# A graph-network stack: scaling the next group's rows before the present group's last two additions

## The diff under test

VectorE calls `messages` for the next group after the sixth of a group's eight additions (`g == G - 3`, with G = 8), ahead of the last two. The first group of a stage gets a call before the loop. No operation is added or dropped.

```diff
@@ -1848,7 +1848,6 @@
                 def sums_round(i, last_round):
                     for j in range(RING):
 
-                        messages(i, j)
                         columns = destinations(mybir.EngineType.DVE, at_agg, D + ZW, i, j)
                         for g in range(G):
                             n = i * (RING * G) + ((before_s * RING + j) * G + g + 1)
@@ -1866,10 +1865,17 @@
                                     scores(i, j + 2)
                                 elif not last_round:
                                     scores(i + 1, j - 2)
+                            if g == G - 3:
+
+                                if j < RING - 1:
+                                    messages(i, j + 1)
+                                elif not last_round:
+                                    messages(i + 1, 0)
                         tell(group_done[j])
 
                 scores(0, 0)
                 scores(0, 1)
+                messages(0, 0)
                 for i in steps.rounds(dve_, ROUNDS - 1, RING * 4):
                     sums_round(i, False)
                 sums_round(ROUNDS - 1, True)
```

## The computation

```python
for l in range(L):                                   # L = 3
    ht = jnp.einsum('nd,rdo->nro', h, W_rel[l])
    msg = ht[src, etype]
    h_rel = jax.ops.segment_sum(msg, dst, num_segments=n)
    h_rel = h_rel + h @ W_loop[l] + b_rel[l]
    z = (h @ W_gat[l]).reshape(n, H, DH)
    el = jnp.sum(z * attn_l[l], axis=-1)
    er = jnp.sum(z * attn_r[l], axis=-1)
    e = jax.nn.leaky_relu(el[src] + er[dst], 0.2)
    m = jax.ops.segment_max(e, dst, num_segments=n)
    ex = jnp.exp(e - m[dst])
    denom = jax.ops.segment_sum(ex, dst, num_segments=n)
    alpha = ex / denom[dst]
    h_gat = jax.ops.segment_sum(alpha[:, :, None] * z[src], dst, num_segments=n)
    ...
```

## The kernel as it stood

| what | value |
|---|---|
| median of three runs | 5306.15 us |
| profiled execution | 5296.74 us, span 5294.9 us |
| busy share of the span: PE, DVE, ACT, POOL | 69%, 56%, 29%, 36% |
| granted TensorE clock, mean over the span | 0.871 |
| granted TensorE clock in three stretches of the Sums stages | 0.75, 0.79, 0.77 |
| POOL's wait for `group_done` (DVEq L1276), by stage: total, longest | 25.2, 8.0; 19.1, 8.0; 21.7, 6.8 us |

### Profiler output for the unedited kernel

The page is one execution under the profiler, slowest core; times in us unless marked ns, Lnnn a source line. Parts: engine busy times, 40 slices in busy tenths (PEclk is TensorE's granted clock), DMA queues, the critical chain, the costliest instruction groups (busy, mean ns, idle before and its releaser), DMA issues.

```text
span 5294.9 us, 80375 instructions
## 1 busy us (share of the span) xinstructions
PE 3679.4 (69%) x22704; PEld 2414.9 (46%) x22705; DVE 2972.5 (56%) x4931; ACT 1551.7 (29%) x3116; POOL 1894.3 (36%) x1920
## 2 busy tenths in 40 slices
PE   6995107888887689686666668666667856666796
PEld 5664105555544344444444454444445444444343
DVE  7778957777678433565444456544445644444202
ACT  0110002566500222253333334333333523333000
POOL 4778870000000000003777700477760067774000
PEclk9999978999999889798777789777779977777898
DMA  2000011455554778396434429634444943343684
GB/s 55 3 3 2 2 13 56 128 147 156 141 201 152 251 275 295 140 369 246 116 115 116 107 111 363 225 114 117 116 96 191 376 150 115 115 116 72 210 263 159
DMA packets 374631, 793.97 MB, mean 150 GB/s; under 512 B 57811, under 2 KB 224561, under 8 KB 359474
## 3 DMA queue, kind: packets, MB, share of 16 engines
q1 hardware_dynamic: 279281, 585.75, 32.3%
q0 software_dynamic: 72704, 164.92, 12.4%
q10 hardware_dynamic: 22464, 40.90, 2.0%
HBM read 501.27 MB, written 289.67 MB: 149 GB/s over the span
## 4 chain that ended last, share of the span: by engine, by line
PE 42%; DVE 25%; issue 11%; POOL 10%; DMA 6%; DVEq 2%; ACT 2%; POOLq 0%; ACTq 0%; SPq 0%
PE ps L1253 15%; POOL records L647 9%; PE ps L1060 9%; PE ps L1109 8%; DVE agg L1860 6%; DVE ring L1845 4%; DMA member<-source_d 2%; PE ps L1156 2%; PE ps L1166 2%; DMA scatter_d<-agg 2%; DVE agg L1737 1%; PE ps L1229 1%; DVE member L1539 1%; DVE agg L1534 1%; DVE edge_rank L1536 1%
## 5 line engine op out<-in xcount | busy, mean ns | idle before, releaser
L1253 PE MATMUL ps<-ring,onehot 128*128 128x260 f32 x2496 | 1100.8, 573 | 636.4 <-DVEq L1276 633.0
L694 POOL DMA_INDIRECT ring<-relation_rows,index x1248 | 1262.8, 1012 | 465.9 <-issue 361.2
L1860 DVE TENSOR_TENSOR agg<-agg,ps 128x260 f32 x1248 | 530.2, 425 | 798.9 <-PE ps L1253 659.1
L676 POOL COPY index<-rel_row 128x8 uint32 (+1 forms) x159 | 51.9, 327 | 2276.5 <-DMA relation_rows<-ring 2275.4
L1253 PEld LDWEIGHTS ps<-ring,onehot 128*128 128x128 f32 x2496 | 521.9, 258 | 662.0 <-issue 651.5
L647 POOL DMA_INDIRECT records<-put_rec,index x400 | 547.9, 1370 | 152.5 <-issue 107.7
L1229 PEld LDWEIGHTS ps<-er_top,member 128*128 128x128 bf16 x3744 | 345.9, 116 | 369.4 <-issue 218.9
L1109 PE MATMUL ps<-ring,hT 128*128 128x512 f32 (+1 forms) x1010 | 425.3, 571 | 76.0 <-DVEq L1276 76.0
L868 ACT ACTIVATE onehot<-lane,minus_local 128x128 f32<-128x128 f32 x1248 | 381.4, 388 | 328.4 <-DVEq L1276 327.9
L1060 PE MATMUL ps<-ring,onehot 128*128 128x256 f32 x1392 | 348.9, 395 | 73.1 <-issue 39.3
L1229 PE MATMUL ps<-er_top,member 128*128 x3744 | 313.6, 176 | 50.6 <-DVEq L1276 46.1
(11 more groups left out here) (356 smaller groups left out, 5520.5 us busy)
## 6 DMA issues: line engine op xcount, KB each, us to landing
relation_rows<-ring SPq DMA_DIRECT2D x78, 2048.0 KB, 7.7
adjacency<-agg SPq DMA_DIRECT2D x600, 128.0 KB, 1.9
ring<-adjacency SPq DMA_DIRECT2D x90, 832.0 KB, 4.8
ring<-adjacency SPq DMA_DIRECT2D x90, 768.0 KB, 5.1
member<-source_d SPq DMA_DIRECT2D x156, 256.0 KB, 4.2
onehot<-scatter_d SPq DMA_DIRECT2D x39, 1024.0 KB, 9.4
member<-member_d SPq DMA_DIRECT2D x156, 256.0 KB
agg<-adjacency SPq DMA_DIRECT2D x35, 832.0 KB, 4.7
```

The lines of the kernel that those rows point to most:

```text
L694: nc.gpsimd.indirect_dma_start(out=ring[j][:, g, 0:width], out_offset=None, in_=table, in_offset=bass.IndirectOffsetOnAxis(ap=index[j][:, ...
L1253: nc.tensor.matmul(slot_ps, onehot[k][:, g, :], ring[j][:, g, :], start=True, stop=True).then_inc(z_sum, 1)
L1860: v.tensor_tensor(at, at, msg_ps[g % MSG_SLOTS], ALU.add).then_inc(z_added, 1)
```

## Expected

VectorE and TensorE taking turns were taken as the limit, GpSimd's gathers close behind. GpSimd's waits 46 plus tail 48 less later first groups 5 gave 89 us, taken as 86 for remaining waits: 5220 us, range 5190 to 5262.

## Measured

The edit saved 2.9% of the run time.

The kernel takes 5146.93 us after the change (5144.98 to 5152.92, 4 runs) against 5308.17 us before (5287.71 to 5315.2, 4 runs). The ratio is 0.971, with a 95% interval of 0.9697 to 0.9723: 161 us less, where 86 were forecast (from 5306 to 5220). (These two medians make 0.970; 5146.93 us against the 5301.14 us of the kernel before in the 15 runs of the experiments make 0.971.) The profiled execution has a span of 5143.1 us against 5294.9.

A forecast was written before the change was run, and what follows sets the result against it.

The forecast's parts named there:

- the loop of VectorE and TensorE was the limit, and the gathers the next one: Sums stages: VectorE and TensorE take turns at 10.92 us a group; GpSimd's gathers need 10.1 us plus index staging.
- the loop shrinks by about 2 us, to about 9: Sums stages: with scaling out from between groups, VectorE's loop shrinks about 2 us per group, to about 9 us.
- GpSimd waits only 69.0 us in all, so that about 46 can come back: GpSimd's waits for group ends, 69.0 us, less the stages' three first waits (8.0, 8.0, 6.8): about 46 us back.
- The tail: Last gather's start to last addition in each Sums stage: 29 us shrinks, giving 16 us a stage, 48 us in all.
- The first groups end later: First group of each Sums stage ends about 1.7 us later, costing 5 us in all.
- The other side, a later group end that GpSimd would wait for: Early scaling only delays group ends by 1.7 us, GpSimd's 45 waits grow: 77 us more, 5383 us; slower 0.03.

## Review

### Why the forecast had the sign and the mechanism, and half the size

**The main cause.** Before the change VectorE and TensorE took turns, and nothing else set the pace of the Sums stages: with six gathers a group instead of eight the kernel before took 5301.74 us, against 5301.14 with eight, ratio 1.0002. The change lets TensorE start on the next group beside the last two additions. With the scaling in its new place but TensorE told of it only after the eighth addition, the kernel took 5277.24 us, ratio 0.9951, against 0.971 with the whole change: 2.4 of the 2.9 points hang on that head start. The mean period of a group, from its first addition to the next group's, falls from 11.3 us to 10.3 (groups 9 to 46 of each stage). That mean has two parts. In the first twelve groups of a stage, while rows still lie ready in the ring, VectorE and TensorE go at 9.3 to 9.8 us a group. From the 25th group on they wait for rows and go at 10.4, the pace of the gathers (10.4), which then are the limit.

**That the loop of VectorE and TensorE was the limit, and the gathers the next one: held.** After the change VectorE waits for gathered rows, 139.9 us put down to them, and with six gathers a group instead of eight the changed kernel took 5059.61 us, 88 us less.

**That the loop shrinks by about 2 us, to about 9: too much, without effect on the sum.** With six gathers the additions of a stage span 482 to 512 us, 9.3 to 9.9 us a group, against 576 to 581 us, 11.1 to 11.2 us, before the change. Over groups 9 to 46 it is 9.4 to 10.05 us against 11.3. The forecast took the scaling as gone from the loop. It is still in it, ahead of the seventh addition: in the six-gather run's trace that addition starts 2.03 us behind the sixth, on average, instead of 0.26, while TensorE starts 3.15 us sooner against the last addition's end. The net is 1.4 us. As the gathers hold the period at 10.4 once the ring's lead is used up, this miss should have cost little; no run isolates it.

**That GpSimd waits only 69.0 us in all, so that about 46 can come back: the step that failed.** 112.3 us came back in GpSimd's account (gathers, the idle time ahead of them, index copies), 1780.6 us before and 1668.3 after. The 69.0 us were the idle time that the trace puts down to group ends, 45 times (25.2, 22.1 and 21.7 us by stage; the 19.1 us in the table of the profile before are of a stretch that ends before the second stage does). That label fell by 40.1 us, close to the forecast's 41 (46 less 5 for the longer first waits). But it names only part of the waits. From the first Sums stage of the kernel before:

```profile
2536.84 0.98 DVE L1860 TENSOR_TENSOR agg<-agg,ps 128x260 f32 x2 [0.26 <-DVE agg L1860]
...
2538.86 1.48 POOL L694 DMA_INDIRECT ring<-relation_rows,index  x1 [1.73 <-DVEq L1276]
...
2548.23 0.98 DVE L1860 TENSOR_TENSOR agg<-agg,ps 128x260 f32 x2 [0.26 <-DVE agg L1860]
...
2550.24 1.56 POOL L694 DMA_INDIRECT ring<-relation_rows,index  x1 [0.91 <-POOL index L676]
```

Both gathers start 1.03 to 1.04 us behind the end of a group's last addition (2537.82 and 2549.21), but only the first wait is put down to the group's end; the second goes by the name of the index copy. Apart from the first four groups of each stage, 104 of 144 groups begin their gathers 1.02 to 1.04 us behind the end of the group that held their buffer, and after the change 3 do. So before the change GpSimd waited for group ends in most groups, and not 45 times. The other 72 of the 112.3 us stood in the same rows under other names: 24.1 as "issue", 13.9 as the index copy, 19.9 in longer index copies and 14.4 in longer gathers.

A copy of 0.20 us and eight gathers of 0.946 us with gaps of 0.30 make 10.2 us a group, and 11.3 were taken. The forecast had nearly this pace of GpSimd, but beside it one group's period of 10.92 us, below the mean of 11.3, and it sized the gain by the label and not by the difference. So about 1 us a group, some 156 us in all and the tail included, was there to win; the forecast's sum of 89 us is 0.57 us a group.

**The tail: right in kind, 48 us forecast, 36.0 measured.** From the last gather's start to the last addition's, the three stages take 27.8, 30.8 and 29.4 us before and 17.6, 17.2 and 17.2 us after. The forecast had 13 us for what is left behind the last gather. Together, 112.3 + 36.0 = 148.3 of the 151.8 us between the two profiled spans.

**The first groups end later: held.** The one long wait of each stage, while the ring fills, grew from 8.0, 8.0 and 6.8 us to 10.1, 10.0 and 8.6, by 1.8 to 2.1 us where 1.7 were forecast.

**The other side, a later group end that GpSimd would wait for: fell.** Its labelled waits for group ends went from 45 to 4. A buffer is refilled four groups later, and the loop that got faster brings the group's end forward by more than the scaling delays it: in 135 of the 144 groups the first gather now starts more than 3 us behind the end of the group that held its buffer.

**The clock is not the cause.** In 400 us stretches inside the three Sums stages the granted clock was 0.76, 0.77 and 0.76 before, and 0.77, 0.76 and 0.79 after. (Of the three stretches in the table of the profile before, the one at 0.79 starts at 3270 us, ahead of the second stage's gathers.)

### What to carry to other kernels

When the limit moves from one loop to another engine, work out that engine's own pace from its undisturbed durations and gaps, and subtract it from the present period. The sum of its labelled waits came out far too small here, as waiting also stood under "issue" and under the index copy, and in stretched instructions. How far behind the event it needs each group of work begins shows a wait that no label names. Work that is pulled ahead on the same engine is not gone: it delays what stands behind it, and the gain is what the other engine can do in that time.

### What the runs showed of the hardware that was not expected

VectorE's scaling holds GpSimd up, as a lock would. The timeline of the kernel before, in the first Sums stage:

```profile
2582.02 1.22 DVE L1845 TENSOR_TENSOR ring<-ring,score 128x1024 f32<-128x1024 f32 x1
2582.22 1.06 POOL L676 COPY index<-rel_row 128x8 uint32 x1
...
2593.20 0.20 POOL L676 COPY index<-rel_row 128x8 uint32 x1
...
2593.48 1.22 DVE L1845 TENSOR_TENSOR ring<-ring,score 128x1024 f32<-128x1024 f32 x1
2593.97 1.56 POOL L694 DMA_INDIRECT ring<-relation_rows,index  x1 [0.57 <-issue]
```

A copy that starts inside the multiply lasts 1.06 us instead of 0.20 and ends 0.04 us behind it (2583.28 against 2583.24). A gather that starts inside it lasts 1.56 us instead of 0.95 and ends 0.83 us behind it (2595.53 against 2594.70). In this trace 120 gathers start inside a multiply, and 115 of them end 0.81 to 0.85 us behind it; the 30 that were under way when a multiply began kept their 0.95 us, on average. The multiply keeps its 1.22 us (1.21 to 1.28). The scaling reads both inputs from SBUF.

The Trainium skill, in "SBUF — State Buffer", section "Who interferes with whom", says that a VectorE instruction with two SBUF inputs contends with a GpSimd instruction that reads SBUF, and calls the port pair that the two engines share an exclusive lock; the copies agree (1.06 us against 0.20). By the same section of the Trainium skill a tensor_tensor did not stall DMA in a probe, and the reason that it infers is that descriptor generation needs the pair's write interface, where a tensor_tensor takes only the read interface; these indirect gathers, which also read their index from SBUF, were held up (1.56 us against 0.95), and the measurement decides.

After the change this still befalls about one gather a group (150 start inside a multiply): the gathers take 1248.4 us where 1248 of the median 0.946 us would take 1180.6. Now that they set the pace, those 68 us lie where they may count; that was not tried.

TensorE's granted clock also differed between the three stages of the run with six gathers a group, 0.69, 0.74 and 0.83, and the additions of a stage spanned 512, 505 and 482 us. Where the gathers set the pace, stages at 0.77, 0.76 and 0.79 differed by 2 us (531.0, 529.0 and 529.0). What lowered the clock, and whether it is the cause of the longer stages, no run shows.
